# Reordering SyncE's loads within a group: steps 2 and 3 first, then the next wo; the next wo is split in steps 5 to 7

## The chip, the cores and the metric

The kernel runs on one core of one Trainium2 chip. The metric is the device time of one launch in microseconds (us), lower is better. A core has five engines that run side by side and meet only at semaphores: TensorE (PE, the matrix unit), VectorE (DVE), ScalarE (ACT), GpSimd (POOL) and SyncE (SP), which computes nothing and issues nearly all loads and stores of this kernel. A semaphore is a counter: an instruction adds to it when it is done, a DMA adds 16 when its data has landed, and an engine that waits for a value takes up nothing that stands behind the wait.

## What is computed

Four residual blocks are applied to x, 8 sequences of 128 tokens with 512 features. The change lies in the third, an attention block with a cache; the first (a gated MLP with adapters), the second (a mixture of low-rank experts) and the fourth (a matmul with a weight chosen for each sequence) are untouched.

```python
x = x + _L0_cond_ref(x, ...)      # gated MLP with LoRA
x = x + _L1_cond_ref(x, ...)      # routed low-rank experts
# third block, _L2_cond_ref: B = 8 sequences, S = 128, HQ = 32 query heads, HK = 8 key heads, D = 128
q, k, v = x @ Wq.T, x @ Wk.T, x @ Wv.T      # per head
q, k = rope(rmsnorm(q)), rope(rmsnorm(k))
k_all = concat([k_cache[block_table], k])   # 512 cached keys and 128 new ones
v_all = concat([v_cache[block_table], v])
probs = softmax(where(valid, q @ k_all.T * SCALE, -1e30))
x = x + (probs @ v_all) @ Wo.T
x = x + _L3_cond_ref(x, ...)      # weight[adapter_ids]
```

## The kernel before, in words

**Groups and steps.** The attention block is cut into G = 8 groups, one for each key head with its QH = 4 query heads. In each group every one of the B = 8 sequences makes one step, so there are 64 steps. In this text a group is g0 to g7 and a step is told by its sequence b, 0 to 7. The function `batches` lays the steps out for ACT, DVE, PE and POOL alike: g0 is written out alone, g1 to g6 are three rounds of a loop whose body holds two groups (L295 to L297; w says which of two weight buffers is used), and g7 is written out again. Inside a group step 0 is written out, steps 1 to 4 are two rounds of a loop over two steps, and steps 5 to 7 are written out. So each engine jumps back a long way between g2 and g3 and between g4 and g5.

**A step on PE** (L1427 to L1488) waits for the inputs of the *next* projection, then makes the scores of its four heads (lines L1209 to L1211 by way of the helper `mm3`, three matmuls per product because every operand is a high and a low part), between and after them the projection of the step that follows (tiles wq with xs_even or xs_odd), then the transposes of the probabilities (L1465), the output projection `project_out` of the step before (tiles wo with oT), the product with the values, and the transposes of the next queries and key (L1393, L1397). The wait that matters here is L1439: in step b of a group from g1 on, PE may not start its scores before the activations xs of step b + 1 have been loaded back from DRAM. Even steps' activations stand in xs_even, odd steps' in xs_odd.

**SyncE's queue** (L448 to L475) is one list, executed in order. For each group it waits until the last projection of the group before is done and loads the next group's projection weights wq (1.5 MB). Then it waits at L456 for the first `project_out` of this group (semaphore s_wo), which frees the buffer of the next output weights, and loads those, wo (1 MB). Then a loop over steps 2 to 7 loads for each step the cached keys and values (`load_kv`, five DMAs, 512 KB), the row mask (`load_mask`, which first waits until the fourth head of the step two before has been masked) and the activations (`load_xs`, two DMAs of 256 KB; in g0 instead `store_xs` writes them out for later groups). Last come the same loads for steps 0 and 1 of the next group. Each buffer but the weights' is double, by even and odd step.

**Splitting the weights.** A loaded weight must be turned into its two parts: ACT copies a rounded high part (`split_wo` and `split_wq` on ACT, L751 to L760, shown in the trace as L640), and then POOL subtracts for wo (L597 to L601) and DVE for wq (L877) to get the low part. A weight is split in four pieces, and `pieces(g, b)` (L323) says which piece of the next group's wq and of its wo is split at the end of step b. Before, both went one piece a step in steps 1 to 4; in g0 wq goes as a whole in step 6. PE waits for all four pieces of wo (L1477, s_wol) ahead of the first `project_out` of the next group's step 0, which still uses the old weights but stands behind that wait.

Of the kernel before, what the change touches and what calls it, by code (L numbers as in the profile page):

```python
# [23 lines left out]
B, S, H = 8, 128, 512  # L24
T = B * S
HALF = T // 2
C = H // P
# [26 lines left out]
def cond_resid_kernel(nc, ap):  # L54
    with ExitStack() as ctx:
# [5 lines left out]
        def pair(name, hi_at, lo_at, shape):  # L61
            return at(name + "_hi", hi_at, shape, F32R), at(name + "_lo", lo_at, shape, F32R)
# [92 lines left out]
        xs_of = [pair("xs_even", 64768, 66816, [P, C, S]), pair("xs_odd", 84992, 87040, [P, C, S])]  # L155
# [95 lines left out]
        def cut(k, n=P):  # L251
            return slice(k * n, (k + 1) * n)
# [47 lines left out]
        def number(eng, value):  # L300
            return value if isinstance(value, int) else eng.snap(value)

        def is_step(i, k):

            return isinstance(i, int) and i == k
# [10 lines left out]
        def one(b):  # L316
            return bass.ds(b, 1)
# [5 lines left out]
        def pieces(g, b):  # L323

            if is_step(g, G - 1):
                return [], []
            if isinstance(b, int):
                return (range(C), []) if is_step(g, 0) and b == B - 2 else ([], [])
            return [] if is_step(g, 0) else [b - 1], [b - 1]


        @block.sync
        def _(sp):
# [64 lines left out]
            def load_wq(g, w):  # L398
                sp.dma_start(wq_in[w][:], ap["wq"][one(g)].rearrange("o p c n -> (o p) c n")).then_inc(s_wqd, 16)

            def load_wo(g, w):
                sp.dma_start(wo_in[w][:], ap["wo"][one(g)].rearrange("o p h n -> (o p) h n")).then_inc(s_wod, 16)

            def load_mask(b, u, n=None):
                if n is not None:
                    sp.wait_ge(s_s[QH - 1], n - 1)
                sp.dma_start(row_mask[u][:], mask_rows[one(b)].to_broadcast([P, KEYS])).then_inc(s_rmd[u], 16)  # L407

            def load_xs(b, u, n):
                sp.wait_ge(s_q, n - 1)  # L410
                sp.dma_start(f32(xs_of[u][0][:]),
                             xs_rows[one(b), :, 0].rearrange("o p c s -> (o p) c s")).then_inc(s_xsd[u], 16)
                sp.dma_start(f32(xs_of[u][1][:]),
                             xs_rows[one(b), :, 1].rearrange("o p c s -> (o p) c s")).then_inc(s_xsd[u], 16)

            def store_xs(b, pair_of):
                sp.wait_ge(s_xsl, b + 1)
                for k in range(2):
                    sp.dma_start(xs_rows[one(b), :, k].rearrange("o p c s -> (o p) c s"), f32(pair_of[k][:])).then_inc(s_xst, 16)

            def load_kv(g, b, u, n=None):

                rows = kv_rows[one(b), :, one(g), :].rearrange("o k g n -> (o k) (g n)")
                if n is not None:
                    sp.wait_ge(s_kt, n - 1)
                for j in range(D // PAGE):
                    sp.dma_start(k_in[u][cut(j, PAGE)].rearrange("a (i n) -> a i n", n=PAGE),  # L427
                                 rows[:, cut(j, PAGE)].rearrange("(i a) n -> a i n", a=PAGE)).then_inc(s_kd[u], 16)
                if n is not None:
                    sp.wait_ge(s_vl, n - 1)  # L430
                sp.dma_start(v_in[u][:], rows[:, D:].rearrange("(c p) n -> p c n", p=P)).then_inc(s_vd[u], 16)  # L431
# [16 lines left out]
            def group(g, w):  # L448
                last = is_step(g, G - 1)
                if not last:  # L450
                    if is_step(g, 0):
                        sp.wait_ge(s_xst, 64)
                    else:
                        sp.wait_ge(s_q, g * B)
                    load_wq(g + 1, 1 - w)
                    sp.wait_ge(s_wo, g * B + 1)  # L456
                    load_wo(g + 1, 1 - w)
                with sp.Fori(1, B // 2) as p:
                    for u in (0, 1):
                        b = sp.snap(p * 2 + u)  # L460
                        n = sp.snap(g * B + b)
                        load_kv(g, b, u, n)
                        load_mask(b, u, n)
                        if is_step(g, 0):
                            store_xs(b, xs_of[u])
                        else:
                            load_xs(b, u, n)
                if not last:
                    if is_step(g, 0):
                        sp.wait_ge(s_xst, 32 * B)  # L470
                    for u in (0, 1):
                        n = number(sp, g * B + B + u)
                        load_kv(g + 1, u, u, n)
                        load_mask(u, u, n)
                        load_xs(u, u, n)  # L475
# [6 lines left out]
            def store(b):  # L482
                sp.wait_ge(s_y, b + 1)
                sp.dma_start(ap["out"][b], y[:, b, :]).then_inc(s_out, 16)

            group(0, 0)
            with sp.Fori(0, G // 2 - 1) as j:
                for w in (1, 0):
                    group(sp.snap(j * 2 + (2 - w)), w)
            group(G - 1, 1)  # L490

            sp.wait_ge(s_wo, G * B - B + 1)
# [17 lines left out]
        def _(gp):  # L510
# [104 lines left out]
            def step(i, g, w, b, u):  # L615
                n = number(gp, i + 1)
                if not isinstance(n, int):
                    gp.to_reg(n)
                for h in range(QH):
                    form_wait(gp)  # L620
                    gp.wait_ge(s_ri[h], n)
                    gp.tensor_scalar(prob[:, h, :], prob[:, h, :], row_inv[:, h:h + 1], 1.0, ALU.mult,  # L622
                                     ALU.mult).then_inc(s_pn, 1)
                if is_step(n, G * B):
                    return
                keys(n)
                rotate(n, 1 - u)
                if is_step(g, 0) and not (isinstance(b, int) and b >= B - 2):
                    xs_lo(number(gp, i + 2), shifted(b, 2), xs_of[u])
                split_wo(g + 1, 1 - w, pieces(g, b)[1])  # L630
# [7 lines left out]
        def _(act):  # L638
# [186 lines left out]
            def step(i, g, w, b, u):  # L825
# [21 lines left out]
                if is_step(g, 0) and not (isinstance(b, int) and b >= B - 2):  # L847
                    if not is_row(b, 0):
                        act.wait_ge(s_xst, n * 32 - 32)
                    act.wait_ge(s_q, n - 1 + 1)  # L850
                    xs_hi(number(act, n + 1), shifted(b, 2), xs_of[u])
                in_wq, in_wo = pieces(g, b)
                if is_step(g, 0) and is_row(b, B - 2):
                    act.wait_ge(s_xsl, B)
# [12 lines left out]
        def _(dve):  # L867
# [264 lines left out]
            def step(i, g, w, b, u):  # L1132
# [48 lines left out]
                if last:  # L1181
                    w3_lo(0)
                split_wq(g + 1, 1 - w, pieces(g, b)[0])

            def add_out(n, rows):
# [383 lines left out]
```

## Time and profile before

| | us |
|---|---|
| median of three runs | 1479.79 |
| lowest and highest of them | 1472.11 and 1479.88 |
| time of the profiled execution | 1476.43 |
| its span, first to last instruction | 1474.8 |
| around the span | 1.6 |

The span is what the trace shows of the profiled execution; the time adds what lies around it. In the span PE is busy 1392.4 us (94%), its weight loads 1205.8, DVE 1004.9, ACT 781.9 and POOL 737.3. The chain of work that ended last, followed back from the end, lies on PE for 84% of the span. Such a profile is read first for what keeps the busiest engine from working, and only then for how long its own instructions take.

### The profile page before, as it was taken

The numbers are of one execution on the slowest core, as the hardware profiler recorded it, in microseconds if no ns is written. First come the engines' busy times: TensorE is split into PE (matmuls) and PEld (weight loads), VectorE is DVE, ScalarE is ACT, GpSimd is POOL, SyncE is SP. The second block draws the span as 40 slices with busy tenths as digits, with TensorE's granted clock in tenths as the row PEclk, the third lists the DMA queues.
The fourth block names the chain that finished last, engine by engine and source line by source line (L and its number), as shares of the span: only waits on it lengthen the run. The fifth ranks groups of instructions, "written<-read, shape, count | busy, mean of one in ns | idle before, by whom it ended". The sixth has DMA issues, their size and how long they took to land.

```text
span 1474.8 us, 25842 instructions
## 1 busy us (share of the span) xinstructions
PE 1392.4 (94%) x7744; PEld 1205.8 (82%) x7744; DVE 1004.9 (68%) x2232; ACT 781.9 (53%) x1624; POOL 737.3 (50%) x906
## 2 busy tenths in 40 slices
PE   7999999899998999799979997999799989999998
PEld 6888877788877888788868887888788878888886
DVE  4544424777775787588657875887588758777777
ACT  3644311566553665465546654655465556555654
POOL 0333145466643665366436653665366446545543
PEclk9899999999998999999989998999899999999999
DMA  7566684242324232433142324332432243222324
GB/s 178 203 224 219 211 269 136 81 115 66 83 74 109 70 88 74 110 88 73 66 109 71 87 74 107 87 78 69 109 87 75 93 104 74 67 67 69 89 109 171
DMA packets 213961, 159.74 MB, mean 108 GB/s; under 512 B 143446, under 2 KB 188119, under 8 KB 208599
## 3 DMA queue, kind: packets, MB, share of 16 engines
q1 hardware_dynamic: 209752, 124.82, 31.0%
q0 software_dynamic: 4096, 33.56, 6.6%
q8 instruction: 52, 0.85, 0.3%
q14 instruction: 61, 0.50, 0.1%
HBM read 152.04 MB, written 39.86 MB: 130 GB/s over the span
## 4 chain that ended last, share of the span: by engine, by line
PE 84%; DVE 4%; SPq 3%; DMA 3%; issue 2%; POOL 1%; ACT 1%; ACTq 0%; POOLq 0%; DVEq 0%
PE ps L1209 24%; PE ps L1211 23%; PE ps L1210 23%; PE ps L1465 10%; DMA xs_even_lo<-xs_rows 2%; PE ps L1393 2%; SPq L427 1%; DMA b_in<-in_b_up 1%; SPq L431 1%; PE ps L1226 1%; DVE w_lo L877 1%; DVE wq_lo L877 1%; PE ps L1397 0%; SPq L407 0%; POOL xs_odd_lo L566 0%
## 5 line engine op out<-in xcount | busy, mean ns | idle before, releaser
L622 POOL TENSOR_SCALAR prob<-prob,row_inv 128x640 f32<-128x640 f32 x256 | 203.0, 807 | 402.9 <-DVE row_inv L1149 398.7
L831 ACT ACTIVATE prob<-prob,neg_max 128x640 f32<-128x640 f32 x256 | 213.1, 833 | 204.2 <-DVE neg_max L1141 204.2
L1141 DVE CUSTOM_DVE_ANT_0 prob<-ps,row_mask,neg_scale 128x640 f32<-128x640 f32 x256 | 224.2, 883 | 133.8 <-PE ps L1211 128.4
L640 ACT ACTIVATE pT_hi<-ps 128x512 fp32r<-128x512 f32 x320 | 170.6, 602 | 198.8 <-PE ps L1465 198.8
L877 DVE TENSOR_TENSOR pT_lo<-ps,pT_hi 128x512 fp32r<-128x512 f32 x320 | 202.4, 680 | 41.1 <-ACT pT_hi L640 41.1
L1209 PE MATMUL ps<-kT_hi,qT_hi 128*128 128x320 f32 x512 | 166.0, 324 | 62.8 <-DMA xs_even_lo<-xs_rows 46.9
L1465 PE MATMUL ps<-ident,prob 128*128 128x128 f32 x1280 | 169.1, 275 | 1.8 <-POOL prob L622 1.8
L1465 PEld LDWEIGHTS ps<-ident,prob 128*128 128x128 f32 x1280 | 146.1, 140 | 28.4 <-POOL prob L622 3.1
L1210 PE MATMUL ps<-kT_lo,qT_hi 128*128 128x320 f32 x512 | 163.6, 320 | 0.0
L1211 PE MATMUL ps<-kT_hi,qT_lo 128*128 128x320 f32 x512 | 163.5, 319 | 0.0
L1209 PEld LDWEIGHTS ps<-kT_hi,qT_hi 128*128 128x128 f32 x512 | 101.2, 198 | 71.9 <-issue 60.7
L550 POOL DMA_DIRECT2D kv_rows<-in_kv x128 | 62.8, 490 | 155.9 <-issue 109.7
L1209 PE MATMUL ps<-pT_hi,v_hi 128*128 128x512 f32 x320 | 136.5, 427 | 0.0
L1211 PE MATMUL ps<-pT_hi,v_lo 128*128 128x512 f32 x320 | 125.8, 393 | 0.0
L1210 PE MATMUL ps<-pT_lo,v_hi 128*128 128x512 f32 x320 | 125.3, 392 | 0.0
L1209 PE MATMUL ps<-wo_hi,oT_hi 128*128 128x512 f32 x260 | 107.4, 413 | 0.0
L1210 PEld LDWEIGHTS ps<-kT_lo,qT_hi 128*128 128x128 f32 x512 | 101.5, 198 | 1.7
L1211 PE MATMUL ps<-wo_hi,oT_lo 128*128 128x512 f32 x260 | 101.9, 392 | 0.0
L1210 PE MATMUL ps<-wo_lo,oT_hi 128*128 128x512 f32 x260 | 101.2, 389 | 0.0
L1211 PEld LDWEIGHTS ps<-kT_hi,qT_lo 128*128 128x128 f32 x512 | 101.1, 197 | 0.0
L570 POOL TENSOR_TENSOR v_lo<-v_in,v_hi 128x512 fp32r<-128x512 f32 x64 | 86.5, 1351 | 8.8 <-ACT v_hi L640 8.8
L573 POOL TENSOR_TENSOR q_rot<-q_a,q_b 128x512 f32<-128x512 f32 x64 | 82.9, 1295 | 14.6 <-DVE q_b L1088 14.6
(243 smaller groups left out, 3458.2 us busy)
## 6 DMA issues: line engine op xcount, KB each, us to landing
kv_rows<-in_kv POOLq DMA_DIRECT2D x128, 256.0 KB, 4.4
k_in<-kv_rows SPq DMA_DIRECT2D x256, 64.0 KB, 3.1
v_in<-kv_rows SPq DMA_DIRECT2D x64, 256.0 KB, 2.8
wq_in<-in_wq SPq DMA_DIRECT2D x8, 1536.0 KB, 7.2
row_mask<-mask_rows SPq DMA_DIRECT2D x64, 160.0 KB, 3.8
w_in<-in_w SPq DMA_DIRECT2D x9, 1024.0 KB, 6.1
wo_in<-in_wo SPq DMA_DIRECT2D x8, 1024.0 KB, 5.6
xs_even_hi<-xs_rows SPq DMA_DIRECT2D x28, 256.0 KB, 3.8
```

The lines of the kernel that those rows point to most:

```text
L550: gp.dma_start(kv_rows[b, cut(j, PAGE)].rearrange("k g n -> k (g n)"), ap["kv"][one(page)].rearrange("o k g n -> (o k) (g n)")).then_inc(s ...
L570: gp.tensor_tensor(v[u][1][:, 0:KC - 1, :], v_in[u][:], f32(v[u][0][:, 0:KC - 1, :]), ALU.subtract).then_inc(s_vl, 1)
L573: gp.tensor_tensor(q_rot[:], q_a[:], q_b[:], ALU.add).then_inc(s_qr, 1)
L622: gp.tensor_scalar(prob[:, h, :], prob[:, h, :], row_inv[:, h:h + 1], 1.0, ALU.mult, ALU.mult).then_inc(s_pn, 1)
L640: return act.activation(out, in_, ACT.Copy)
L831: act.activation(prob[:, h, :], prob[:, h, :], ACT.Exp, bias=neg_max[:, h:h + 1], scale=-1.0, accum_out=row_sum[:, h:h + 1]).then_inc(s_e, 1)
L877: return dve.tensor_tensor(out, in_, f32(hi), ALU.subtract)
L1141: dve.tensor_tensor_reduce(out=prob[:, h, :].rearrange("p (k n) -> p k n", k=2), in0=ps[:, bank:bank + 2, 0:KHALF], in1=row_mask[u][:].rea ...
L1209: pe.matmul(out, left[0], right[0], start=first, stop=False)
L1210: pe.matmul(out, left[0], right[1], start=False, stop=False)
L1211: return pe.matmul(out, left[1], right[0], start=False, stop=last)
L1465: ins = pe.transpose(ps[:, c % 4, cut(h)], prob[:, h, cut(c)], ident[:])
```

## The change

`pieces` now gives no piece of wo to the loop steps 1 to 4; it gives piece 0 to step 5, pieces 1 and 2 to step 6 and piece 3 to step 7. The pieces of wq stay where they were. In SyncE's list the loads of steps 2 and 3 move ahead of the wait for s_wo and of the load of wo, and the loop that follows covers steps 4 to 7. Nothing is added or left out: each group makes the same DMAs, copies and subtractions.

```diff
@@ pieces
-                return (range(C), []) if is_step(g, 0) and b == B - 2 else ([], [])
-            return [] if is_step(g, 0) else [b - 1], [b - 1]
+                in_wq = range(C) if is_step(g, 0) and b == B - 2 else []
+                return in_wq, {B - 3: [0], B - 2: [1, 2], B - 1: [3]}.get(b, [])
+            return [] if is_step(g, 0) else [b - 1], []
@@ group, on SyncE
                     load_wq(g + 1, 1 - w)
+
+                def load_step(b, u):
+                    n = number(sp, g * B + b)
+                    load_kv(g, b, u, n)
+                    load_mask(b, u, n)
+                    if is_step(g, 0):
+                        store_xs(b, xs_of[u])
+                    else:
+                        load_xs(b, u, n)
+
+                for u in (0, 1):
+                    load_step(2 + u, u)
+                if not last:
                     sp.wait_ge(s_wo, g * B + 1)
                     load_wo(g + 1, 1 - w)
-                with sp.Fori(1, B // 2) as p:
+                with sp.Fori(2, B // 2) as p:
                     for u in (0, 1):
-                        b = sp.snap(p * 2 + u)
-                        n = sp.snap(g * B + b)
-                        load_kv(g, b, u, n)
-                        load_mask(b, u, n)
-                        ...
+                        load_step(sp.snap(p * 2 + u), u)
```

SyncE's queue at the start of an even group of the loop, before. An ISA row is the register work and the wait ahead of a DMA, "waits" names the semaphore (projected_out is s_wo, scores_masked3 the mask of the fourth head), k_in_145, v_in_143, row_mask_181 and xs_even are the buffers of even steps:

```order
L399 ISA [waits q_projected]
L399 DMA wq_in_140<-in_wq 128x3072
L456 REGISTER_ALU
L402 ISA [waits projected_out]
L402 DMA wo_in_142<-in_wo 128x2048
L458 UNCONDITIONAL_BRANCH
...
L427 ISA [waits k_blocks_turned]
L427 DMA k_in_145<-kv_rows 32x16x32
...
L407 ISA [waits scores_masked3]
L407 DMA row_mask_181<-mask_rows 128x640
L411 ISA [waits q_projected]
L411 DMA xs_even_hi<-xs_rows 128x512
```

And the same place now (lines have moved by one):

```order
L400 ISA [waits q_projected]
L400 DMA wq_in_140<-in_wq 128x3072
L426 REGISTER_ALU
L428 ISA [waits k_blocks_turned]
L428 DMA k_in_145<-kv_rows 32x16x32
...
L408 DMA row_mask_181<-mask_rows 128x640 [waits scores_masked3]
L412 DMA xs_even_hi<-xs_rows 128x512 [waits q_projected]
...
L408 DMA row_mask_182<-mask_rows 128x640 [waits scores_masked3]
L412 DMA xs_odd_hi<-xs_rows 128x512 [waits q_projected]
L414 DMA xs_odd_lo<-xs_rows 128x512
L403 ISA [waits projected_out]
L403 DMA wo_in_142<-in_wo 128x2048
```

The wait for projected_out and the load of wo stood ahead of step 2's loads; they now stand behind those of steps 2 and 3, and step 2's keys follow wq at once.

POOL at the end of a step of the loop over steps 1 to 4 before, with the next step's first work behind:

```order
L591 TENSOR_SCALAR k_rot<-k_sum,rstd 128x128 [waits k_rope_sum,kT_new,constants]
L599 ISA
L600 ISA [waits wo_hi]
L600 TENSOR_TENSOR wo_lo<-wo_in_141,wo_hi 128x512
L618 ISA
L622 TENSOR_SCALAR prob<-prob,row_inv 128x640 [waits row_inverse0,constants]
```

And POOL at the end of step 6 now:

```order
L598 TENSOR_SCALAR k_rot<-k_sum,rstd 128x128 [waits k_rope_sum,kT_new,constants]
L606 REGISTER_ALU
L607 TENSOR_TENSOR wo_lo<-wo_in_141,wo_hi 128x512 [waits wo_hi]
L606 REGISTER_ALU
L607 TENSOR_TENSOR wo_lo<-wo_in_141,wo_hi 128x512 [waits wo_hi]
L629 TENSOR_SCALAR prob<-prob,row_inv 128x640 [waits row_inverse0,constants]
```

Between k_rot and the next prob stood one subtraction in each of steps 1 to 4 and none in steps 5 to 7; now there is none in steps 1 to 4, one in 5 and 7 and two in 6.

## Rows read from the trace of the kernel before

**Rows 1.** The page: granted clock in 40 slices; the chain by line.

```profile
PEclk9899999999998999999989998999899999999999
...
PE ps L1209 24%; PE ps L1211 23%; PE ps L1210 23%; PE ps L1465 10%; DMA xs_even_lo<-xs_rows 2%; PE ps L1393 2%; SPq L427 1%; DMA b_in<-in_b_up 1%; SPq L431 1%; PE ps L1226 1%; DVE w_lo L877 1%; DVE wq_lo L877 1%; PE ps L1397 0%; SPq L407 0%
```

**Rows 2.** PE's waits: engine, line, waited for: us in total, times, longest.

```profile
PE ps L1209 <- DMA xs_even_lo<-xs_rows: 46.9, 6, 9.2
PE ps L1209 <- issue: 5.7, 2, 3.4
```

**Rows 3.** Windows between L1397 starts, a step each: length, busy by engine, clock, DMA.

```profile
446.19:472.71 26.52, 19.24 (x102) 17.02 (x101) 12.90 (x32) 9.70 (x22) 8.97 (x11) 0.81 0.55 145
590.33:616.66 26.33, 18.80 (x102) 16.55 (x101) 12.92 (x32) 9.71 (x22) 8.98 (x11) 0.87 0.56 147
739.32:767.14 27.82, 18.58 (x103) 16.33 (x101) 12.89 (x32) 9.71 (x22) 8.98 (x11) 0.82 0.56 138
884.76:912.42 27.66, 19.80 (x102) 17.55 (x101) 12.89 (x32) 9.70 (x22) 8.98 (x11) 0.81 0.53 140
1032.39:1059.46 27.07, 19.55 (x102) 17.32 (x101) 12.89 (x32) 9.71 (x22) 8.96 (x11) 0.81 0.57 143
1177.02:1203.52 26.50, 19.02 (x103) 16.78 (x101) 12.91 (x32) 9.71 (x22) 8.98 (x11) 0.87 0.56 145
1321.00:1337.77 16.77, 16.77 (x102) 14.84 (x101) 12.86 (x32) 9.62 (x22) 8.98 (x11) 1.00 0.30 73
616.66:633.47 16.81, 16.81 (x103) 14.89 (x102) 13.74 (x33) 10.88 (x24) 10.88 (x12) 1.00 0.30 74
717.36:739.32 21.96, 18.58 (x103) 16.34 (x101) 13.06 (x32) 9.71 (x22) 8.98 (x11) 0.92 0.07 13
1013.04:1032.39 19.35, 17.04 (x102) 14.78 (x101) 13.01 (x32) 9.63 (x22) 8.98 (x11) 1.00 0.08 17
```

**Rows 4.** Timeline (start, length, engine, line) where step 0 of g2 ends.

```profile
588.41 0.34 SPq L402 DMA_DIRECT2D wo_in<-in_wo  x1
...
592.31 0.39 PE L1211 MATMUL ps<-pT_hi,v_lo 128*128 128x512 f32 x1
...
594.72 0.33 SPq L413 DMA_DIRECT2D xs_even_lo<-xs_rows  x1
...
600.23 0.60 PE L1209 MATMUL ps<-kT_hi,qT_hi 128*128 128x320 f32 x1 [7.53 <-DMA xs_even_lo<-xs_rows]
```

**Rows 5.** Timeline of SP, then PE, in step 7 of g2.

```profile
709.12 0.43 SPq L413 DMA_DIRECT2D xs_odd_lo<-xs_rows  x1
...
719.33 0.39 PE L1211 MATMUL ps<-pT_hi,v_lo 128*128 128x512 f32 x1
```

**Rows 6.** DMA issues from 707 to 720 us: KB each, us to landing.

```profile
wq_in<-in_wq SPq DMA_DIRECT2D x1, 1536.0 KB, 6.6
...
xs_odd_lo<-xs_rows SPq DMA_DIRECT2D x1, 256.0 KB, 4.1
```

**Rows 7.** DMA issues, from 755 to 768 us and then from 736 to 752.

```profile
k_in<-kv_rows SPq DMA_DIRECT2D x4, 64.0 KB, 2.8
...
k_in<-kv_rows SPq DMA_DIRECT2D x8, 64.0 KB, 3.9
```

**Rows 8.** DMA queues from 717 to 724 us: packets, MB, share of 16 engines.

```profile
q8 instruction: 3, 0.05, 4.4%
q14 instruction: 8, 0.07, 3.1%
```

**Rows 9.** Timeline: POOL around a wo piece; POOL in g0's step 7; a `project_out`.

```profile
635.89 1.92 POOL L600 TENSOR_TENSOR wo_lo<-wo_in,wo_hi  x1 [2.55 <-ACT wo_hi L640]
640.45 0.80 POOL L622 TENSOR_SCALAR prob<-prob,row_inv 128x640 f32<-128x640 f32 x1 [2.65 <-DVE row_inv L1149]
...
419.65 3.24 POOL L622 TENSOR_SCALAR prob<-prob,row_inv 128x640 f32<-128x640 f32 x4 [10.87 <-DVE row_inv L1149]
...
712.28 0.48 PE L1209 MATMUL ps<-wo_hi,oT_hi 128*128 128x512 f32 x1
```

More of the change, by code:

```diff
@@ L455, in group @@
                     load_wq(g + 1, 1 - w)
+                def load_step(b, u):
[9 more added lines that the diff above has]
+                if not last:
                     sp.wait_ge(s_wo, g * B + 1)
                     load_wo(g + 1, 1 - w)
-                with sp.Fori(1, B // 2) as p:
+                with sp.Fori(2, B // 2) as p:
                     for u in (0, 1):
-                        b = sp.snap(p * 2 + u)
-                        n = sp.snap(g * B + b)
-                        load_kv(g, b, u, n)
-                        load_mask(b, u, n)
[L464 to L467, printed above, removed]
+                        load_step(sp.snap(p * 2 + u), u)
                 if not last:
```

## The prediction

> **What bounds the kernel now.** I read the page's clock and chain first. The chain that ended last is PE nearly throughout, and the only load of the attention block with a share of its own in it is xs_even_lo, 2% [rows 1]. Beside it the chain has SyncE's issues of keys and values (L427, L431), which no engine needs that early; they are there because xs_even stands behind them in the queue. PE's waits then say how often: six times for xs_even_lo, 46.9 us together, 9.2 the longest, and twice, 5.7 us, for nothing that the profile shows [rows 2].
>
> The windows tell what a wait really costs. Cut from one L1397 to the next, a step is 16.77 us in g7 and 16.81 us in a step of g2 that also splits a piece of wq and of wo; PE is busy all of it at a granted clock of 1.00. The six windows that end with L1397 of step 1 of g1 to g6 are 26.52, 26.33, 27.82, 27.66, 27.07 and 26.50 us [rows 3]. There are no others like them; g0 stores its activations and g7 has no next wo, and both are free of it. So the bound is PE at full pace, with one hole in each of six groups.
>
> Why the hole: SyncE issues the next wo at 588.41, when step 0 of g2 has made its `project_out`. Only then come step 2's keys, values, mask and activations, and xs_even_lo is issued at 594.72. PE has made its last matmul of step 0 at 592.31 + 0.39 = 592.70 and starts again at 600.23, after 7.53 us [rows 4]. The granted clock in that window is 0.87, and in the others 0.81 to 0.87: after such an idle PE works for a while at 1.2 GHz in place of 2.4 [rows 3]. That is why a window is 9.7 to 11.0 us too long while the wait itself is 46.9 / 6 = 7.8 us on average.
>
> **The change part by part.**
>
> *The loads of step 2 go ahead of wo.* Step 2's activations now depend on nothing later than the wait of its mask, which is for the fourth head of step 0. That is just the state in which steps 3 to 7 already run: their mask and activations leave when the step two before has masked its fourth head. A row of such a step: in step 7 of g2 xs_odd_lo is issued at 709.12 [rows 5] and lands 4.1 us later [rows 6], at 713.2; PE ends the step at 719.33 + 0.39 = 719.72 [rows 5]. It has 6.5 us to spare. Step 2 in the changed kernel is earlier still, because its keys and values no longer stand between. So the hole closes wholly: the six windows add to 161.90 us, six full steps of 16.78 are 100.68, and the difference is **61.2 us** [rows 3]. The price of the slow clock is in it, since it is measured from window to window. From below, the waits alone would give 46.9 [rows 2]; I take 61.2, since g7's same step shows both gone, wait and clock.
>
> *What is late next at that place?* PE's start also waits for the low parts of the queries and keys, whose engines are not named in PE's waits at that point [rows 2]; g7's step 1 has the same work without the wo wait and is 16.77. I take nothing.
>
> *The load of wo goes behind step 3's activations.* It is now issued in step 1, right behind xs_odd of step 3. The nearest row is step 7 of g2, where the larger wq is issued right behind xs_odd and xs_odd still lands in 4.1 us [rows 5, 6]. So step 3's activations are in time by the same 6.5 us. Behind wo stand the keys and values of step 4, needed in step 3, a whole step later. Cost nothing; if wo took all the engines first, its transfer would be no longer than wq's 6.6 us [rows 6], and xs_odd_lo would be about 0.1 us late.
>
> *The wait on s_wo* is met long before SyncE comes to it, in step 0. What was queued behind it, the loads of steps 2 and 3, isn't any more.
>
> *The pieces of wo leave steps 1 to 4.* These steps run at 16.81 with a piece and 16.77 without [rows 3], PE busy throughout, so at most 0.04 us a step comes back; I count nothing.
>
> *The pieces come into steps 5 to 7.* For ACT a piece is a copy ahead of the next oT_hi; two in step 6 are less than the wq and the wo piece that steps 1 to 4 bore together. For POOL the subtraction takes 1.92 us, began at 635.89 and left 2.65 us of idle before the next prob [rows 9]. Two of them need another 1.92, and 0.7 us is left; without a wq piece ahead of them they also begin earlier. In g0 four pieces of wq stand ahead on ACT in step 6, but POOL was idle 10.87 us before step 7's prob, and two subtractions are 3.8 [rows 9]. Cost nothing; uncovered it would be below 1.9 us in each of 7 groups, 13 us.
>
> *PE's wait for all of wo (s_wol)* now ends with step 7's piece. `project_out` starts 719.72 - 712.28 = 7.4 us before a step's end [rows 5, 9], so 9.4 us after its start. The subtraction of a piece ends at 635.89 + 1.92 = 637.81. The L1397 before it stands at 633.47, and a step ends 719.72 - 717.36 = 2.36 us after its L1397, so that is 2.0 us into the next step [rows 3, 5, 9]. Over 7 us are left. Nothing.
>
> *The two idles at the jumps.* The windows of step 0 of g3 and g5 are 21.96 and 19.35 us, 5.2 and 2.6 us too long [rows 3]: PE waits 3.4 and 2.3 us for nothing named, just where its program jumps back [rows 2]. At the first of them eleven packets of instructions are read within 7 us [rows 8], while the queue of loads is quiet: wq is issued at about 710.2 and has landed 6.6 us later, near 717 [rows 6]. In the changed kernel the keys and values of step 2 follow wq at once, 2048 small rows and more, and are in flight some 4 us longer, to about 721, across that reading of code (an estimate: 2.8 us for keys [rows 7] and somewhat more for values behind them). This is what the change makes worse. Its price isn't in the trace; the nearest rows are the same key loads alone, 2.8 us to landing, and beside other loads, 3.9 us [rows 7]: 1.1 us for one transfer. From below nothing, and even a gain of the whole 7.8 us can't be excluded by a row, though nothing speaks for it. From above three packets in series slowed by 1.1 us, and both stalls then long enough for the slow clock, which the first shows as 1.8 us beyond its idle and the second as 0.3: 3.3 + 1.5 at most for each, about 10 us together. I take 1.5 us each, **3 us**, nearer to one slowed packet than to three.
>
> This place is where two rules of the Trainium skill speak against the change. "Runtime: NRT & Kernel Launch", section on instruction fetch mechanics, says that fetching is sequential, and a taken branch out of the window forces a fetch by DMA before the engine can go on; the trace agrees, with 2.3 and 3.4 us of idle at the two jumps and no idle where a group follows without one. "DMA: Bandwidth & Descriptors", section on queues, rings and completion order, says that each DMA engine takes turns between the queues that have work for it, a packet at a time; by that, code would wait behind the new loads. By both the loss is real and the sum is the 1418 above or the first rival below; without them it would be 1476.4 - 61.2 = 1415.2.
>
> *The sum* is made against the profiled execution, 1476.4: 1476.4 - 61.2 + 3 = **1418.2 us**. The three runs and the profiled one have a mean of 1477.1, 0.6 above it, and I forecast 1419. By the median of the runs it would be 1421.6, by the lowest 1413.9.
>
> **The rivals.**
>
> *Code loads suffer more than I think.* As worked out, 10 us in place of 3, or a similar loss at other group starts, where the new loads also run: 1426 on the profiled run, to 1430 by the median. For it: the first stall was longer than the second by 1.1 us, so such reads do vary. Against: small transfers. 1424 to 1436.
>
> *The stall moves to step 2.* If the load of wo holds up step 3's activations by more than the 6.5 us to spare, PE waits at the start of step 2 instead. The DMA engines would have to serve wo first. At 3 us late, with the slow clock's 2, six groups give back 30 us: about 1449. Against it: wq behind xs_odd does no such thing [rows 6].
>
> *The change doesn't do what it says.* If the wait at step 1 was not for the queue's order but for the activations' own transfer, moving it up gains little. Issued at 594.72 and needed at 592.70 [rows 4], it could not be in time, but it lands in about 5.3 us; steps 3 to 7 show the order that the change gives, without a wait. A rest of 2 us in each of six groups would give 1419 + 6 x (2 + 2) = 1443.
>
> *Slower than before.* The last piece of wo is now split in step 7. If it came later than 9.4 us into the next group's step 0, PE would stop at s_wol ahead of `project_out` in 7 groups. To eat up 61.2 us, each stop would have to cost 8.3 us or more, the piece thus be over 15 us late against the 2 us into the step that the rows give. From there on it would be slower: at 10 us each, 1419 + 70 = 1489. A piece waits for the load of wo alone, which lands in step 1 or 2, three steps earlier, so nothing carries it there.
>
> **How the numbers follow.** Forecast, all six holes closed and 0 to 5 us lost at the jumps, 1411 to 1424: 0.74. Code loads worse: 0.14. Stall moved to step 2, in whole or in part: 0.05. A rest of the wait: 0.04. Slower: 0.02, and 0.01 for a change within 0.5%. The range is 1409 to 1433: down to the lowest run with all of 61.2 and 2 us of luck at the jumps, up to the median's basis, 1479.8 - 61.2 + 10 = 1428.6, and a few us of the rivals. About what a measurement of this kernel can tell from no change is 0.5%, 7.4 us: faster by more 0.97, within 0.01, slower 0.02.
>
> **What would show it.** Right: PE's waits have no row for xs_even_lo; each of the six windows of step 1 is 16.8 us at a clock of 1.00; xs_even of step 2 is issued about 6 us into step 0, ahead of wo; POOL idles before prob in step 7 by at least 0.5 us. The two windows at the jumps show the second term, at 21.96 and 19.35 before. Wrong: a row for xs_odd_lo in PE's waits (the stall has moved), an idle ahead of the wo matmuls (the last piece is late), or a clock below 1.00 in steps that have no idle.

## The result, and the profile after

| | before | changed |
|---|---|---|
| median of four runs each, us | 1476.49 | 1420.88 |
| lowest and highest | 1472.11 and 1479.88 | 1416.74 and 1421.71 |
| profiled execution, us | 1476.43 | 1416.74 |
| its span, us | 1474.8 | 1415.1 |

The ratio is 0.9619, with a 95% interval of 0.9581 to 0.9658: the changed kernel takes 3.8% less time, 55.6 us by the medians and 59.7 by the profiled executions. The forecast was 1419, with a range of 1409 to 1433.

The page of the changed kernel, granted clock in 40 slices and the chain by line (lines have moved by seven on the compute engines), against [rows 1]:

```profile
PEclk9999999999999999999999999999999999999999
...
PE ps L1216 24%; PE ps L1218 23%; PE ps L1217 23%; PE ps L1472 10%; PE ps L1400 2%; DMA b_in<-in_b_up 1%; DVE wq_lo L884 1%; PE ps L1233 1%; DVE w_lo L884 1%; ACT prob L838 1%; DVE prob L1148 1%; PE ps L1404 0%; ACT b_up L647 0%; POOL rstd L590 0%; POOL xs_odd_lo L573 0%
```

The load of xs_even_lo and SyncE's issues of keys and values are no longer among the lines of the chain, and no slice has a clock digit of 8 any more. PE's waits, against [rows 2]; the columns are line, waited for, us in total, times, longest:

```profile
PE ps L1216 <- issue: 4.9, 2, 2.8
PE ps L1216 <- DVE wq_lo L884: 4.6, 1, 4.6
...
PE ps L1216 <- POOL xs_odd_lo L573: 4.1, 4, 2.3
```

The row for the load of xs_even_lo is missing, and the two idles at the jumps are shorter, 4.9 us for 5.7. The wait for wq_lo, the low part of the next projection weights in g0, has grown from 3.5 to 4.6 us; before, its row was

```profile
PE ps L1209 <- DVE wq_lo L877: 3.5, 1, 3.5
```

The windows of the changed kernel, one step each as in [rows 3] (start and end, length, then the busy time and number of instructions of PE, its weight loads, DVE, ACT and POOL, the granted clock, the share of the DMA engines and GB/s): the six that had a hole, the two at the jumps, and two more, steps 7 of g0 and of g1, that I had counted at nothing.

```profile
447.19:463.96 16.77, 16.77 (x102) 14.85 (x101) 12.85 (x32) 9.62 (x22) 8.97 (x11) 1.00 0.41 120
581.84:598.63 16.79, 16.79 (x102) 14.86 (x101) 12.85 (x32) 9.62 (x22) 8.98 (x11) 1.00 0.40 121
720.68:737.48 16.80, 16.80 (x103) 14.88 (x101) 12.86 (x32) 9.63 (x22) 8.98 (x11) 1.00 0.47 120
855.44:872.22 16.78, 16.78 (x102) 14.86 (x101) 12.85 (x32) 9.62 (x22) 8.97 (x11) 1.00 0.44 128
992.29:1009.08 16.79, 16.79 (x102) 14.87 (x101) 12.84 (x32) 9.63 (x22) 8.97 (x11) 1.00 0.46 121
1126.96:1143.74 16.78, 16.78 (x103) 14.86 (x101) 12.87 (x32) 9.62 (x22) 8.98 (x11) 1.00 0.46 121
699.31:720.68 21.37, 18.51 (x102) 16.18 (x101) 13.24 (x32) 10.25 (x23) 10.23 (x12) 0.92 0.34 79
972.92:992.29 19.37, 17.13 (x102) 14.78 (x101) 13.20 (x32) 10.19 (x23) 10.23 (x12) 1.00 0.39 96
407.08:430.21 23.13, 18.56 (x102) 16.31 (x101) 17.58 (x36) 13.55 (x28) 12.45 (x13) 0.93 0.32 105
547.82:565.01 17.19, 17.12 (x103) 14.80 (x101) 13.15 (x32) 10.80 (x25) 11.54 (x13) 1.00 0.44 145
```

The same last two windows in the kernel before:

```profile
408.89:429.43 20.54, 17.04 (x103) 14.78 (x102) 16.49 (x36) 12.46 (x26) 8.99 (x11) 1.00 0.30 111
556.62:573.55 16.93, 16.93 (x102) 14.83 (x101) 12.93 (x32) 9.72 (x22) 8.97 (x11) 1.00 0.36 136
```

From these and the windows of the other steps the span of the one execution is accounted for against that of the other, 1415.1 - 1474.8 = -59.7:

| stretch | us |
|---|---|
| six windows of step 1, g1 to g6: 100.71 against 161.90 | -61.2 |
| two windows at the jumps: 40.74 against 41.31 | -0.6 |
| step 7 of g0: 23.13 against 20.54, of which 1.1 is the wait and 1.5 the slower clock behind it | +2.6 |
| step 7 of g1, g3 and g5, about 0.26 each | +0.8 |
| step 0 of g1, g2, g4 and g6: 67.45 against 67.04 | +0.4 |
| the rest: 1.0 ahead of the first window, 0.7 in step 0 of g0 | -1.7 |

SyncE's queue around step 0 of g2 in the changed kernel (start, length, engine, line) shows the new order at work: wq leaves in step 7 of g1 and wo in step 1 of g2:

```profile
557.24 0.34 SPq L400 DMA_DIRECT2D wq_in<-in_wq  x1
557.83 4.40 SPq L428 DMA_DIRECT2D k_in<-kv_rows  x4
562.41 2.88 SPq L432 DMA_DIRECT2D v_in<-kv_rows  x1
...
573.61 0.43 SPq L414 DMA_DIRECT2D xs_even_lo<-xs_rows  x1
...
590.40 0.43 SPq L414 DMA_DIRECT2D xs_odd_lo<-xs_rows  x1
591.01 0.34 SPq L403 DMA_DIRECT2D wo_in<-in_wo  x1
```

Step 2's xs_even_lo is issued at 573.61. The L1404 (L1397 before) of step 0 stands at 581.84 and the step ends 2.4 us behind it, so the load leaves 10.6 us ahead of the need; in [rows 4] it left 2 us after the need. Step 3's xs_odd_lo has wo right behind it and lands all the same in 4.9 us, with wo in 7.2:

```profile
wo_in<-in_wo SPq DMA_DIRECT2D x1, 1024.0 KB, 7.2
...
xs_odd_lo<-xs_rows SPq DMA_DIRECT2D x1, 256.0 KB, 4.9
```

### The profile page after: what moved, and what is told of

It is laid out like the page before. It is cut to its first block, busy times and chain, and to the rows that moved or that the text cites. A ratio compares the mean times of both kernels' runs of the same rounds, so it can differ in the third digit from the quotient of the medians.

```text
span 1415.1 us, 25627 instructions
## 1 busy us (share of the span) xinstructions
PE 1379.6 (97%) x7744; PEld 1193.9 (84%) x7744; DVE 1006.2 (71%) x2232; ACT 780.9 (55%) x1624; POOL 722.9 (51%) x906
## 4 chain that ended last, share of the span: by engine, by line
PE 84%; DVE 6%; issue 3%; ACT 2%; POOL 2%; SPq 1%; DMA 1%; ACTq 0%; POOLq 0%; DVEq 0%
PE ps L1216 24%; PE ps L1218 23%; PE ps L1217 23%; PE ps L1472 10%; PE ps L1400 2%; DMA b_in<-in_b_up 1%; DVE wq_lo L884 1%; PE ps L1233 1%; DVE w_lo L884 1%; ACT prob L838 1%; DVE prob L1148 1%; PE ps L1404 0%; ACT b_up L647 0%; POOL rstd L590 0%; POOL xs_odd_lo L573 0%
## 5 line engine op out<-in xcount | busy, mean ns | idle before, releaser
L1216 PE MATMUL ps<-kT_hi,qT_hi 128*128 128x320 f32 x512 | 161.7, 316 | 16.0 <-issue 4.9
L1217 PE MATMUL ps<-kT_lo,qT_hi 128*128 128x320 f32 x512 | 159.9, 312 | 0.0
L1218 PE MATMUL ps<-kT_hi,qT_lo 128*128 128x320 f32 x512 | 159.7, 312 | 0.0
L1216 PEld LDWEIGHTS ps<-kT_hi,qT_hi 128*128 128x128 f32 x512 | 97.9, 191 | 22.8 <-issue 10.5
L1217 PEld LDWEIGHTS ps<-kT_lo,qT_hi 128*128 128x128 f32 x512 | 98.1, 192 | 2.1
L1218 PEld LDWEIGHTS ps<-kT_hi,qT_lo 128*128 128x128 f32 x512 | 97.7, 191 | 0.0
```

What stands on the lines that cost most here:

```text
L1216: pe.matmul(out, left[0], right[0], start=first, stop=False)
L1217: pe.matmul(out, left[0], right[1], start=False, stop=False)
L1218: return pe.matmul(out, left[1], right[0], start=False, stop=last)
```

## The experiments

Three questions were left. What in the old order made the hole, and is all of the new one needed? What costs 2.6 us at the start of g0's step 7? And why were the idles at the jumps no longer than before? The runs changed_again, wo_after_two, none_in_six and queue_only ran in the same rounds, where the kernel before had a median of 1474.48 us, so their medians can be compared with each other. Edits are shown against the changed kernel unless the text says otherwise.

**The changed kernel again.** No edit.

> The changed kernel once more, beside three variants on the same chip. Theory: no wait of PE for xs_even_lo, six windows of step 1 at 16.8 us; the one new cost is at the start of g0's step 7, where POOL's two wo subtractions overlap DVE's four wq subtractions, window 23.1 us against 20.5 before. Time about 1420. Rival, that this cost was chance of one execution: the window is back near 20.5.

1420.35 us (1417.91 to 1422.85, six runs), ratio 0.9637 (0.9611 to 0.9664). The six windows are 16.8 us. The window of g0's step 7 is 23.85 and PE's wait there 4.56: so the longer wait is no chance of one execution.

**Wo after step 2's loads, pieces in steps 1 to 4.**

```diff
-                for u in (0, 1):
-                    load_step(2 + u, u)
+                load_step(2, 0)
                 if not last:
                     sp.wait_ge(s_wo, g * B + 1)
                     load_wo(g + 1, 1 - w)
+                load_step(3, 1)
...
-                in_wq = range(C) if is_step(g, 0) and b == B - 2 else []
-                return in_wq, {B - 3: [0], B - 2: [1, 2], B - 1: [3]}.get(b, [])
-            return [] if is_step(g, 0) else [b - 1], []
+                return (range(C), []) if is_step(g, 0) and b == B - 2 else ([], [])
+            return [] if is_step(g, 0) else [b - 1], [b - 1]
```

> Wo pieces back in steps 1 to 4, and SyncE's wait and load of wo between step 2's and step 3's loads. Theory: only step 2's activations had to come ahead of the wo wait. Wo is issued at its project_out in step 0 and lands before the end of step 1, where its first piece is due; step 3's loads wait for step 1 anyway. No stall in any group, and g0's step 7 window falls back from 23.1 to 20.5: 1417 to 1418, 3 below the changed kernel. Rival, that step 3 must come first too: a wait for xs_odd_lo or a late wo piece in step 1 or 2, six windows over 20 us, over 1440.

1415.38 us (1412.28 to 1417.58), 5.0 below the changed kernel's median of the same rounds, and its slowest run is below the changed kernel's fastest, 1417.91. The waits:

```profile
PE ps L1215 <- issue: 4.9, 2, 2.6
...
PE ps L1215 <- DVE wq_lo L883: 3.5, 1, 3.5
```

PE has no wait for the load of activations from g1 on and none for wo. So only step 2 had to come ahead, and the pieces need not have moved at all. It gained more than the 3 us expected; 1.1 is the wait for wq_lo, 0.7 the windows of step 7 and 0.4 those of step 0. The rest isn't told apart from chance in the slow clock after the jumps and in step 7 of g0 (22.05 us here, not the 20.5 expected).

**No piece in step 6.** Pieces 0 and 1 in step 5, 2 and 3 in step 7.

```diff
-                return in_wq, {B - 3: [0], B - 2: [1, 2], B - 1: [3]}.get(b, [])
+                return in_wq, {B - 3: [0, 1], B - 1: [2, 3]}.get(b, [])
```

> As the changed kernel, but step 5 splits wo pieces 0 and 1, step 6 none, step 7 pieces 2 and 3. Theory, POOL's wo subtractions slow DVE's wq subtractions at the end of g0's step 6: DVE's four take 3.55 us again in place of 4.62, the window is 20.5 in place of 23.1, time 2.6 to 3.4 below the changed kernel, 1417 to 1418. Rival, that ACT's two more copies or the later oT_hi do it: also gone here, but then DVE's four would have been at 3.55 in the changed kernel. Rival, that two pieces at the end of step 7 hold up step 0 of the next group: seven windows longer by up to 1 us.

1416.99 us (1414.41 to 1417.83), 3.4 below the changed kernel. PE's wait for wq_lo is 3.5 again. Here are DVE's four wq subtractions in g0's step 6 in the changed kernel with POOL's two wo subtractions, and then DVE's four in this one (start, length):

```profile
409.32 4.62 DVE L884 TENSOR_TENSOR wq_lo<-wq_in,wq_hi 128x768 fp32r<-128x768 f32 x4
411.58 3.49 POOL L607 TENSOR_TENSOR wo_lo<-wo_in,wo_hi 128x512 fp32r<-128x512 f32 x2 [4.61 <-ACT wo_hi L647]
```

```profile
409.66 3.55 DVE L884 TENSOR_TENSOR wq_lo<-wq_in,wq_hi 128x768 fp32r<-128x768 f32 x4
```

With POOL at work the four take 4.62 us, without it 3.55. The window itself was 22.94 here, against the 20.5 expected, since PE ran at the slower clock for part of it (0.85), which it did not in the profiled execution of the kernel before (1.00). So of the +2.6 in the account 1.1 is the wait, and the rest is that clock. It followed the wait of 3.5 us here, in wo_after_two and in queue_only, and failed to follow it only in the kernel before; it followed every wait of 4.6. That the change brings this clock is therefore not shown.

**One piece in step 6.** Pieces 0 and 1 in step 5, 2 in step 6, 3 in step 7.

```diff
-                return in_wq, {B - 3: [0], B - 2: [1, 2], B - 1: [3]}.get(b, [])
+                return in_wq, {B - 3: [0, 1], B - 2: [2], B - 1: [3]}.get(b, [])
```

> The changed kernel with wo pieces 0 and 1 in step 5, piece 2 in step 6, 3 in step 7. Half the dose of POOL's work beside DVE's last wq subtraction in g0. In the changed kernel that subtraction takes 2.02 us, 1.07 more than its three fellows, and POOL's first wo subtraction runs 1.55 us across its start. Theory, DVE is held until the POOL instruction that runs is over: one piece does it alone, 2.02 us again and PE's wait 4.57. Rival, the cost goes with the amount of POOL work: about 1.5 us and a wait near 4.0. The windows of step 7 in g1 to g6 that grew by 0.25 us should fall back to 16.93 if two pieces made them longer.

1418.91 us (1416.38 to 1420.65), ratio 0.9644 (0.9618 to 0.9670).

```profile
408.16 4.62 DVE L884 TENSOR_TENSOR wq_lo<-wq_in,wq_hi 128x768 fp32r<-128x768 f32 x4
410.42 1.55 POOL L607 TENSOR_TENSOR wo_lo<-wo_in,wo_hi 128x512 fp32r<-128x512 f32 x1 [4.61 <-ACT wo_hi L647]
```

Half the POOL work costs DVE the same 1.07 us. The price doesn't go with the amount: DVE's last subtraction is held once, by the POOL instruction that was running. The windows of step 7 in g1, g3 and g5 stayed at 17.13 to 17.15, against 17.12 to 17.19 in the kernels with two pieces, 16.95 to 16.99 with none and 16.91 to 16.95 before. So one piece lengthens them like two, against what was expected; why a piece in step 6 does this was not followed further.

**The old pieces with SyncE's new order.**

```diff
-                in_wq = range(C) if is_step(g, 0) and b == B - 2 else []
-                return in_wq, {B - 3: [0], B - 2: [1, 2], B - 1: [3]}.get(b, [])
-            return [] if is_step(g, 0) else [b - 1], []
+                return (range(C), []) if is_step(g, 0) and b == B - 2 else ([], [])
+            return [] if is_step(g, 0) else [b - 1], [b - 1]
```

> SyncE's new order with the old places of the wo pieces, 1 to 4. Theory: from g1 on wo is issued about 7.5 us into step 1 and lands some 7 us later, at 14.5 of 16.8, so ACT's copy at the end of step 1 is just in time and no window grows. In g0 wo stands behind the store of step 3's activations at the end of step 1, lands about 7 us into step 2, and ACT, held at its piece, brings exp late: one window of step 2 near 23 us. Sum 1418 + 6 = 1424. Rival, that moving the pieces is needed in every group: six more windows over 18 us, over 1430. Rival, that the pieces' move is what closed the stalls: 1477.

1421.92 us (1420.13 to 1423.44). No window from g1 to g6 grew, but for the slower clock after the second jump (20.75 us against 19.37 in the changed kernel). In g0 ACT stands at its first piece, in the timeline of ACT:

```profile
329.27 0.63 ACT L646 ACTIVATE wo_hi<-wo_in  x1 [9.02 <-DMA wo_in<-in_wo]
```

It waits 9.02 us for wo, exp comes late, and the window of step 2 is 24.78 us instead of 17.7. So with wo behind step 3 the pieces did have to move, but for g0 alone, and for 7 us. The whole is only 1.6 us above the changed kernel, in part because the meeting of POOL and DVE in g0 (1.1 us) and the longer windows of steps 7 and 0 (1.2 us) are gone here; the rest isn't told apart from chance.

**The pieces alone.** The edit is to the kernel before: the new `pieces`, SyncE's old order.

```diff
-                return (range(C), []) if is_step(g, 0) and b == B - 2 else ([], [])
-            return [] if is_step(g, 0) else [b - 1], [b - 1]
+                in_wq = range(C) if is_step(g, 0) and b == B - 2 else []
+                return in_wq, {B - 3: [0], B - 2: [1, 2], B - 1: [3]}.get(b, [])
+            return [] if is_step(g, 0) else [b - 1], []
```

> The kernel before with the wo pieces moved to steps 5 to 7 and SyncE's order as it was. Theory: the six holes stay, windows of step 1 of 26.3 to 27.8 us, and the last of DVE's four wq subtractions in g0 takes 2.0 us instead of 0.95, 1 to 2.5 us more: the time is that of the kernel before or up to 3 us longer, 1475 to 1480. Rival, that lighter steps 1 to 4 are worth something by themselves: below 1470.

1474.78 us (1471.28 to 1478.29, ten runs) against 1472.67 before, ratio 1.0017 (1.0004 to 1.0030). All six holes stay, in windows of 25.7 to 27.6 us:

```profile
PE ps L1210 <- DMA xs_even_lo<-xs_rows: 44.6, 6, 8.6
PE ps L1210 <- DVE wq_lo L878: 4.6, 1, 4.6
```

This half of the change gains nothing and costs about 2 us.

**The wait first, the transfer last.**

```diff
+                if not last:
+                    sp.wait_ge(s_wo, g * B + 1)
                 for u in (0, 1):
                     load_step(2 + u, u)
                 if not last:
-                    sp.wait_ge(s_wo, g * B + 1)
                     load_wo(g + 1, 1 - w)
```

> The changed kernel, but SyncE waits for s_wo ahead of step 2's loads and loads wo only behind step 3's. Which half of the old order made the hole, the wait or the 1 MB transfer? Theory, the wait: step 2's loads leave at the time of the first project_out, keys and values take SyncE about 4.5 us, xs_even_lo is issued about 1 us after PE has ended step 0 and lands 4 us later: waits of 4 to 5 us in g1 to g6, windows of step 1 near 23.5 us, some 1460. Rival, the transfer: with wo behind, the waits fall below 1 us and the time is under 1430.

1462.09 us (1459.38 to 1465.47), ratio 0.9931 (0.9910 to 0.9953).

```profile
PE ps L1217 <- DMA xs_even_lo<-xs_rows: 34.1, 6, 6.2
```

The waits are still 5.1 to 6.2 us. The megabyte of wo in front of the activations was a small part: with it behind, 1472.67 - 1462.09 = 10.6 us come back, of the 1474.48 - 1420.35 = 54.1 that the whole change gives in the rounds of the first four. Some 44 us hang on where the wait stands in the queue. The six windows say the same: 161.90 us before, 149.5 here and 100.71 in the changed kernel.

**Step 2's loads late.** Nothing in flight while PE jumps back.

```diff
+                sp.wait_ge(s_s[QH - 1], number(sp, g * B + 1))
                 for u in (0, 1):
                     load_step(2 + u, u)
```

> The changed kernel, but step 2's loads as a whole wait until step 0 has masked its fourth head, so that no keys or values are in flight while PE jumps back. Theory of the prediction: these loads slow the reads of code, 1.5 us at each of the two jumps, so the idles there fall by 1 us or more against 2.8 and 2.1 and the time by 3. Rival: the idles stay at 2.1 to 3.1 as in every kernel so far, time 1420. Step 2's activations are then issued some 4 us later, at 10.5 of 16.8 us, and land near 15: no stall; if they are late, six windows over 17.

1418.31 us (1417.17 to 1419.19), ratio 0.9637 (0.9618 to 0.9657). The idles at the jumps are 2.27 and 2.60 us with the DMA engines at a share of 0.02, within the spread of the other kernels. No window is longer than in the changed kernel but where the slower clock lasted longer, after the second jump above all (21.31 us, clock 0.92).

**Crowded.** The reverse: two more DMAs of 512 KB in 128-byte rows behind step 2's values; their result is used by nothing. The DRAM tensor `spare`, its semaphore and the wait for it at the end of the kernel are left out of the lines shown.

```diff
                     load_kv(g, b, u, n)
+                    if isinstance(b, int) and b == 2:
+                        for j in range(2):
+                            sp.dma_start(spare[one(g), j]..., kv_rows[2 + j, :, :, 0:32]).then_inc(s_spare, 16)
                     load_mask(b, u, n)
```

> The changed kernel with two more DMAs of 512 KB in rows of 128 bytes, DRAM to DRAM, right behind step 2's values in each group; nothing uses their result. It is the reverse of keys_late, a triple dose of small rows across the jumps. Theory of the prediction: idles at the two jumps of 4 us and more, time over 1424. Rival: idles still 2 to 3 us. In either case the loads behind them get later; xs_even is issued 6 us into step 0, when the extra rows may still be moving, so a wait for xs_even_lo of a few us in six groups is possible, which the windows of step 1 keep apart from the jumps.

1419.28 us (1416.23 to 1420.88), ratio 0.9642 (0.9618 to 0.9666). The idle at the first jump, cut out as a window of its own, in the kernel before, the changed one and the crowded one. The columns are as above; the last but one is the share of the DMA engines (the packets' times added up, which can pass 1). Of the crowded kernel both jumps are shown:

```profile
719.72:723.10 3.38, 0.00 (x0) 0.03 (x1) 0.00 (x0) 0.60 (x1) 0.00 (x0) 1.00 0.03 10
```

```profile
701.68:704.44 2.76, 0.00 (x0) 0.03 (x1) 0.00 (x0) 0.60 (x1) 0.48 (x1) 0.94 0.42 106
```

```profile
702.14:704.29 2.15, 0.00 (x0) 0.03 (x1) 0.00 (x0) 0.60 (x1) 0.49 (x1) 1.00 1.10 224
974.88:977.66 2.78, 0.01 (x2) 0.03 (x1) 0.00 (x0) 0.60 (x1) 0.50 (x1) 1.00 1.29 198
```

The longest idle is the one with the DMA engines empty, and with them full one is short and one is not. All profiles together, two jumps each:

| kernels | jumps | idle, mean (lowest, highest) | window, mean | followed by a window clock of 0.92 |
|---|---|---|---|---|
| before, pieces_only, wait_first: DMA share 0.02 to 0.04 | 6 | 2.50 (2.10, 3.38) | 19.9 | 1 |
| keys_late: DMA share 0.02 | 2 | 2.43 (2.27, 2.60) | 21.2 | 2 |
| the other seven: DMA share 0.07 to 1.29 | 14 | 2.47 (2.14, 3.09) | 20.8 | 11 |

The idle doesn't depend on the traffic. What does differ is how often PE then runs at 1.2 GHz for part of the window: after 1 of the 6 jumps with the old wait ahead of step 2's loads, after 13 of the 16 without it, keys_late with its quiet queue among them. No run here shows why.

## Why the prediction was right, and where it wasn't

**The bound and the size: right.** The six windows fell from 161.90 to 100.71 us, 61.2 as summed. Measuring from L1397 to L1397 and not by the wait was what made the size right: the waits themselves are 46.9 us, and the 14 us on top are PE at the slower clock after them.

**The cause: right, and now shown.** wait_first keeps the wait and moves the transfer, and most of the hole stays; pieces_only keeps SyncE's order, and all six holes stay.

**The load of wo behind step 3: right.** xs_odd_lo landed in 4.9 us for the 4.1 of [rows 6], and no wait appeared. Nor did one for the last piece of wo, and POOL had 3.06 us of idle before prob in step 7 of g1, where at least 0.5 was expected. That it had to stand behind step 3 I didn't ask; wo_after_two shows that it didn't.

**The pieces in steps 5 to 7, "Cost nothing": wrong.** The step that failed is the one on g0, where I looked at ACT's queue and at POOL's idle before prob and counted both covers as enough. They were. I left out the engine that works beside POOL: DVE's fourth wq subtraction, for which PE waits, takes 2.02 us instead of 0.95 while POOL subtracts wo, 4.62 - 3.55 = 1.07 in all, and the wait grows by as much. none_in_six takes it away, one_in_six keeps it with half the work. In the groups after g0 the pieces cost another 0.8 us in steps 7 and 0.4 in steps 0, and why they do is open.

The trace of before had a sign of it, and it shows who pays. [rows 9] has a wo subtraction of 1.92 us in a loop step, where DVE had begun a wq subtraction 0.19 us earlier:

```profile
635.70 0.95 DVE L877 TENSOR_TENSOR wq_lo<-wq_in,wq_hi  x1
```

All 24 such meetings in that trace are alike: DVE came first and was not lengthened, and POOL took 1.92 us and ended 1.16 us after DVE. In g0's step 6 of the changed kernel POOL's instruction began at 411.58 and DVE's fourth at 411.92, so there it was DVE that was held, and POOL's second subtraction behind it took 1.98. In all of these meetings the one that started later was held. In step 6 of g1 of the changed kernel, where DVE has no wq subtraction, POOL takes 1.28 us for each of two:

```profile
549.38 2.56 POOL L607 TENSOR_TENSOR wo_lo<-wo_in,wo_hi 128x512 fp32r<-128x512 f32 x2 [1.67 <-ACT wo_hi L647]
```

The Trainium skill, "SBUF — State Buffer", section on who interferes with whom, says that a DVE instruction with two inputs in SBUF contends with a GpSimd instruction that reads SBUF. DVE's subtraction wq_in - wq_hi is one, and the trace agrees, with 1.07 us.

**The jumps, +1.5 us each: wrong in the mechanism.** The term was 3 us and measured -0.6 in the profiled execution. The new loads are in flight there, as I said, but the idle doesn't depend on them: crowded filled the DMA engines across the jumps and the idles were 2.15 and 2.78 us, keys_late emptied them and they were 2.27 and 2.60. What did come, though not in the profiled execution, is what I had counted only in the upper bound: over all profiles the slower clock follows the jumps more often in the new order, and a window there is 0.9 us longer on average, with an equal idle.

That the idle has to do with reading code was argued from its place, where the program jumps back and nowhere else. The kept traces show more. In each of the 22 jumps one 16 KB packet of the instruction queue q8 is being read as the idle begins (in one it starts 0.07 us later), and PE starts again 1.7 to 2.1 us after that packet has ended, so the idle is longer by as much as the packet is later. The longest, 3.38 us, stands behind a packet that took 2.21 us, with the queue of loads quiet; the others took 0.96 to 1.49, in the crowded kernel 1.01 and 1.23. What fills the 1.7 to 2.1 us isn't shown.

The Trainium skill, "Runtime: NRT & Kernel Launch", section on instruction fetch mechanics, says that a taken branch out of the window forces a fetch by DMA before the engine can go on; the traces fit with it, with 2.1 to 3.4 us at each long jump. The Trainium skill, "DMA: Bandwidth & Descriptors", section on queues, rings and completion order, says that each DMA engine takes turns between the queues that have work for it; the loss that the prediction drew from that doesn't show in these idles, at a DMA share of 0.02 or of 1.29.

**The sum.** That 1419 lies so near 1420.88 is partly luck. In the profiled execution the 3 us for the jumps, which did not come, stand against 3.8 us that I hadn't counted, the +2.6, +0.8 and +0.4 of the account, and 1.5 of these are the slower clock in g0. In the later rounds the gain was 54.1 us for the 58.1 forecast, and the kernel before had a median of 1474.48 for the 1477.1 that I started from: two errors that again cancel in part.

**The rivals.** None of the four came. The one that ended slower, a late last piece at s_wol, has no wait of PE in any of the profiles.

## What to carry to other kernels

An in-order load queue is read by its waits: a load that is needed soon must not stand behind a wait that ends later than the load's own conditions, whatever its size. Here a wait ahead of loads that didn't depend on it cost about 44 us, 3% of the time, and the transfer behind it another 11; moving one step's loads was enough. When small work is moved to a quiet place for one engine, look at what the other engines do at that moment: POOL had several us to spare, and the subtraction still cost 1 us on DVE where PE was waiting for DVE. A single pair of executions is a poor measure of a term that the slower clock can double: count it over all the profiles there are. The version to keep is wo_after_two, 0.9602 of the kernel before (0.9576 to 0.9629), below the changed kernel and with the smaller edit.

## What was not expected of the hardware

POOL and DVE hold each other up by whole instructions, and the later one pays: where POOL began 0.34 us ahead, its subtraction cost DVE's 1.07 us, and two cost the same as one; where DVE began 0.19 us ahead, in 24 meetings, DVE lost nothing and POOL took 1.92 us instead of 1.28. The idle at a long jump back is 2.1 to 3.4 us and doesn't depend on the DMA engines' load, at a share of 0.02 or at 1.29; it ends 1.7 to 2.1 us after one packet of instructions. Whether PE then runs at 1.2 GHz for a while isn't settled by the length of the idle: after 2.15 us (crowded) the window had a mean clock of 0.92, after 2.52 (wait_first) one of 1.00, and after 3.5 us of waiting for wq_lo one of 1.00 before and 0.85 in none_in_six. Each time it happens it costs 1.5 to 2.4 us, which is much of what two runs of the same kernel differ by.
